# More pairs computed with the batch on partitions, fewer sums on ScalarE, and top layers placed in waits

## The edit

Far steps now also exist for pairs 8 and 9 against the features of pairs 12 to 15 (read from `raw`, as gathered) in every block, and in the first block for pairs 4 to 7 against pairs 8 to 15 as well. The near steps of these pairs are dropped: a block has 68 near steps in place of 76, the first block 36. Of a far step's sixteen sums ScalarE takes ten in place of twelve (eight in the first block), VectorE the others, in more than one instruction where the columns of `cz` don't adjoin. The schedule may place pieces of the top layers where TensorE would wait for gathered rows. Gathers of a block's pairs 4 to 15 now also wait until the block before has finished the new far steps. The first block's sums need a fifth chunk of the first top layer.

```diff
-ACT_SEGS = 12
-CROSSES = [(PAIRS - KEPT) * s for s in SUBS]
+ACT_SEGS = [8, 10, 10, 10, 10]
+MIRROR = [[(8, 3), (9, 3)] for t in range(BLOCKS)]
+MORE = [(n, g) for g in (2, 3) for n in range(4, 8)]
+MIRROR[0] = MIRROR[0] + MORE
+FAR = []
+for t in range(BLOCKS):
+    steps = [(n, 0) for n in range(KEPT, PAIRS)]
+    if t:
+        at = steps.index((11, 0)) + 1
+        steps = steps[:at] + MIRROR[t] + steps[at:]
+    else:
+        steps = sorted(steps + MIRROR[t], key=lambda step: max(step[0], 4 * step[1] + 3))
+    FAR.append([(n, g, s) for n, g in steps for s in range(SUBS[t])])
+FARS = [len(steps) for steps in FAR]
...
+def needs(far):
+    return max(far[0], 4 * far[1] + 3 if far[1] else 0) + 1
...
-    more = [(m, n) for m in (range(n) if n < KEPT else range(KEPT, n))]
+    more = [(m, n) for m in (range(n) if n < KEPT else range(KEPT, n)) if (m, n // 4) not in MIRROR[1]]
+    if n // 4 == 2:
+        more.sort(key=lambda step: step[0] < 8)
...
+NEAR_OF = [[p for p in range(len(NEAR)) if NEAR[p][0] is None or (NEAR[p][0], NEAR[p][1] // 4) not in MIRROR[t]]
+           for t in range(BLOCKS)]
...
+        def make(where):
+            nonlocal pe, act
+            pieces.setdefault(where, []).append(todo.pop(0))
+            pe += max(3.412 * WIDE[t - 1] / PARTS[t - 1] / BANK, 1.5) + 0.4
+            act = max(act, pe) + 0.2 + WIDE[t - 1] / PARTS[t - 1] / 1200
...
+                while todo and crossed and pe + 1.5 < landed[len(turned)]:
+                    make((t, i, 0))
                 turn((t, i, 0))
...
-                    elif n >= KEPT and r >= RAWS:
-                        pool.wait_ge(x_turned, raw_pair(r - RAWS) + 1)
+                    if n >= KEPT and t >= 1:
+                        pool.wait_ge(x_turned, t * PAIRS + n - (3 if n >= 8 else 7))
+                    if n == KEPT and t >= 1 and MIRRORED[t - 1]:
+                        pool.wait_ge(prods_ready, MIRRORED[t - 1])
...
-                    for k, c in enumerate(Z_ORDER):
-                        last = layer1(t, o, c, bank, h) if o < H1 // P else layer2(t, o - H1 // P, k, bank, h)
+                    for c in z_order(t) if o < H1 // P else range(H1 // P):
+                        last = layer1(t, o, c, bank, h) if o < H1 // P else layer2(t, o - H1 // P, c, bank, h)
...
-                for e in range(ACT_SEGS):
+                for e in range(ACT_SEGS[t]):
                     c = cz_cols(t, k)[e]
-                    one = cprods_segs(CSTART[t] + k, e, e + 1)
+                    one = cprods_segs(FSTART[t] + k, e, e + 1)
                     last = nc.scalar.activation(one, one, ACT.Copy, accum_out=cz[:, c:c + 1])
...
-                by = kept[t % 2][:, s * KEPT_COLS:(s + 1) * KEPT_COLS]
+                if g:
+                    dve.wait_ge(x_ready, t * PAIRS + 4 * g + 4)
+                c = (s if t or g == 0 else g - 1) * KEPT_COLS
+                by = (raw if g else kept[t % 2])[:, c:c + KEPT_COLS]
...
+                cols = cz_cols(t, k)
+                e = ACT_SEGS[t]
+                while e < SEGS:
+                    more = next(m for m in range(SEGS - e, 0, -1) if cols[e + m - 1] - cols[e] == m - 1)
+                    last = nc.vector.tensor_reduce(
+                        cz[:, cols[e]:cols[e] + more],
+                        cprods_segs(FSTART[t] + k, e, e + more).rearrange("p (a n) -> p a n", n=D),
+                        AXIS.X, ALU.add)
+                    e += more
+                last.then_inc(dve_summed, 1)
```

More of the change, by code:

```diff
@@ L43 @@
     GROUP += [n] * len(more)
-NEARS = len(NEAR)
-OWN_AT = [NEAR.index((None, g)) for g in range(4)]
-STEPS = [NEARS + c for c in CROSSES]
+NEAR_OF = [[p for p in range(len(NEAR)) if NEAR[p][0] is None or (NEAR[p][0], NEAR[p][1] // 4) not in MIRROR[t]]
+           for t in range(BLOCKS)]
+NEARS = [len(steps) for steps in NEAR_OF]
+OWN_AT = [[steps.index(NEAR.index((None, g))) for g in range(4)] for steps in NEAR_OF]
+STEPS = [NEARS[t] + FARS[t] for t in range(BLOCKS)]
 START = [sum(STEPS[:t]) for t in range(BLOCKS + 1)]
-CSTART = [sum(CROSSES[:t]) for t in range(BLOCKS + 1)]
-CROSS_COL, NEAR_COL, CHUNK_COL = {}, [], []
+NSTART = [sum(NEARS[:t]) for t in range(BLOCKS + 1)]
+FSTART = [sum(FARS[:t]) for t in range(BLOCKS + 1)]
+FAR_COL, NEAR_COL, CHUNK_COL = {}, {}, []
 col = 0
@@ L56 @@
     if n >= KEPT:
-        CROSS_COL[n] = col
+        FAR_COL[n, 0] = col
         col += KEPT_COLS
-    for p in range(NEARS):
-        if GROUP[p] == n:
-            NEAR_COL.append(col)
+    for p in range(len(NEAR)):
+        if GROUP[p] == n and (NEAR[p][0] is None or (NEAR[p][0], n // 4) not in MIRROR[0]):
+            NEAR_COL[p] = col
             col += P
+for g in (2, 3):
+    CHUNK_COL.append(col)
+    for m in sorted(m for m, k in MIRROR[0] if k == g):
+        FAR_COL[m, g] = col
+        for k in range(4):
+            if (m, 4 * g + k) in NEAR:
+                NEAR_COL[NEAR.index((m, 4 * g + k))] = col + k * P
+        col += KEPT_COLS
 CHUNK_COL.append(col)
@@ L68, with row_of, z_order @@
 RAWS = 4
-ROUNDS = NEARS // 2
 BURST = 4
-BURSTS = NEARS // BURST
-CHUNK_ROUNDS = [16, 16, 6]
-SUMMED = len(CHUNK_ROUNDS)
+ROUNDS = [n // 2 for n in NEARS]
+RSTART = [sum(ROUNDS[:t]) for t in range(BLOCKS + 1)]
+BURSTS = [n // BURST for n in NEARS]
+SUMMED = 3
 CHUNKS = SUMMED + 1
-CHUNK_END = [sum(CHUNK_ROUNDS[:c + 1]) for c in range(SUMMED)]
+def row_of(p):
+    return p // 2 // 16, p // 2 % 16
+CHUNK_END = [[sum(row_of(steps[2 * r])[0] <= c for r in range(ROUNDS[t])) for c in range(SUMMED)]
+             for t, steps in enumerate(NEAR_OF)]
+for steps in NEAR_OF:
+    for r in range(len(steps) // 2):
+        p, q = steps[2 * r:2 * r + 2]
+        assert row_of(p)[0] == row_of(q)[0] and (p + q) % 2
 DENSE = 16
 DENSE_ROW = P - DENSE
-CROSS_ROWS = [r for r in range(DENSE_ROW) if r % 32 >= 2 * CHUNK_ROUNDS[-1]]
+FAR_ROWS = [r for r in range(DENSE_ROW) if r % 32 >= 2 * (row_of(len(NEAR) - 1)[1] + 1)]
+assert len(FAR_ROWS) == SEGS * (4 + len(MIRROR[1]))
 Z_ORDER = [0, 1, 3, 2]
+def z_order(t):
+    return Z_ORDER if t else Z_ORDER + [CHUNKS]
 MLPS = H1 // P + H2 // P + 1
@@ L92, with z_place @@
 FIRST_LAYER = [TOPS[t] + H1 // P * PARTS[t] for t in range(BLOCKS)]
-def chunk_of(r):
-    c = next(c for c in range(SUMMED) if r < CHUNK_END[c])
-    return c, r - (CHUNK_END[c] - CHUNK_ROUNDS[c])
+def z_place(n, g):
+    if (n, g) in MORE:
+        at = SEGS * MORE.index((n, g))
+        return CHUNKS, list(range(at, at + SEGS))
+    if g or n < 8:
+        at = SEGS * (4 + MIRROR[1].index((n, g)) if g else n - KEPT)
+        return 2, FAR_ROWS[at:at + SEGS]
+    return CHUNKS - 1, list(range(SEGS * (n - 8), SEGS * (n - 7)))
+THIRD = [max(k for k, (n, g, s) in enumerate(FAR[t]) if z_place(n, g)[0] == 2) + 1 for t in range(BLOCKS)]
 def schedule():
     order, turns, pieces, cross, sums, waiting = [], {}, {}, {}, {}, 0
-    reduce = (64 * (SEGS - ACT_SEGS) + 150) / 960
     pool, pe, dve, act = 4.0, 0.0, 0.0, 0.0
-    turned, landed, left_done, acc_done, to_sum = [], [], [], [], []
+    turned, landed, left_done, acc_done, to_sum, mirrored = [], [], [], [], [], {}
     def land(g):
@@ L113, in land @@
         t, n = divmod(g, PAIRS)
[L114 to L117, removed]
+        if t and n >= KEPT:
+            pool = max(pool, turned[g - 4 if n >= 8 else g - 8])
+            if n == KEPT:
+                pool = max(pool, mirrored.get(t - 1, 0))
         pool += 2.5 * SUBS[t]
@@ L144, in schedule @@
         crossed = t == 0
-        spread = (BURSTS - 1) / len(todo) if len(todo) > H1 // P + MLPS else 0
+        spread = (BURSTS[t] - 1) / len(todo) if len(todo) > H1 // P + MLPS else 0
         last, since = {}, -9
+        reduce = (64 * (SEGS - ACT_SEGS[t]) + 150) / 960
+        last_near, last_far = {}, {}
+        for j, p in enumerate(NEAR_OF[t]):
+            for n in range(4 * NEAR[p][1], 4 * NEAR[p][1] + 4) if NEAR[p][0] is None else NEAR[p]:
+                last_near[n] = j
+        for k, (n, g, s) in enumerate(FAR[t]):
+            last_far[n] = k
+        def make(where):
[3 more added lines that the diff above has]
+            act = max(act, pe) + 0.2 + WIDE[t - 1] / PARTS[t - 1] / 1200
         def may_turn():
@@ L154, in may_turn @@
             n = g % PAIRS
[L155 to L158, removed]
+            free = near > last_near[n] and far > last_far.get(n, -1)
+            return g // PAIRS == t + 1 and free and len(here) > last.get(n, 0) + 3 and pe > landed[g] + 1
         for i in range(STEPS[t]):
             ready = len(turned) - t * PAIRS
[L162 to L165, removed]
+            can_near = near < NEARS[t] and ready > GROUP[NEAR_OF[t][near]]
+            can_far = far < FARS[t] and ready >= needs(FAR[t][far])
+            due = far * (NEARS[t] - 7) < (near - 7) * FARS[t]
+            while not (can_near or can_far) or not can_near and near < NEARS[t] \
                     and (near < 7 or pe > landed[len(turned)] + 1):
```

(150 more changed lines are left out.)

62 lines of the change are left out of this document (29 added, 33 removed).

## The program it belongs to

```python
e = jnp.stack([tbl_0[ids[:, 0]], ..., tbl_31[ids[:, 31]]], axis=1)      # 2048 x 32 x 64
idx_i, idx_j = np.triu_indices(32, k=1)                                 # 496 pairs of features
left = jnp.einsum('bpd,pde->bpe', e[:, idx_i, :], W)
z = jnp.sum(left * e[:, idx_j, :], axis=-1)                             # 2048 x 496
h = jnp.concatenate([z, dense_ctx], axis=1)                             # 2048 x 512
h = jnp.maximum(h @ W_top1 + b_top1, 0.0)                               # 512 wide
h = jnp.maximum(h @ W_top2 + b_top2, 0.0)                               # 256 wide
y = h @ W_top3
```

## The kernel as it stood

| what | value |
|---|---|
| time, median of 3 runs | 814.46 us |
| profiled execution: its own time, its span | 815.4 us, 813.6 us |
| TensorE matmuls, busy | 776.4 us (95% of the span) |
| VectorE, busy | 643.8 us (79%) |
| ScalarE, busy | 621.6 us (76%) |
| GpSimd, busy | 484.6 us (60%) |
| chain that ended last, by engine | PE 84%, DVE 5%, ACT 5% |
| 90 to 100 us: PE, DVE, ACT busy, granted clock | 7.72, 1.91, 0.48 us, 0.66 |
| 300 to 426 us: PE, DVE, ACT busy | 125.78, 114.02, 113.22 us |
| first transpose of `cz` for the first block (L553) | 86.4 us |

### Its profile

How to read it: one execution, slowest core, us unless ns; L and a number is a source line. 1 busy time by engine, 2 the same in 40 slices (tenths; PEclk the granted TensorE clock), 3 DMA queues, 4 the chain that set the end, 5 groups by cost and what they waited for, 6 DMA issues and landing times.

```text
span 813.6 us, 16402 instructions
## 1 busy us (share of the span) xinstructions
PE 776.4 (95%) x4592; PEld 324.5 (40%) x4592; DVE 643.8 (79%) x765; ACT 621.6 (76%) x4756; POOL 484.6 (60%) x516
## 2 busy tenths in 40 slices
PE   2888889999999999999999999999999999999998
PEld 1455334443433343333334443443334443434333
DVE  1677478889987778999987878888987888898960
ACT  1557197688966869999877969889885969889782
POOL 6767777777777777777777777776277740000000
PEclk9999899999999999999999999999999999999999
DMA  4771211111122111112122121112022110001000
GB/s 135 230 223 34 48 47 27 46 29 48 27 53 54 27 43 37 29 27 55 27 54 53 27 54 28 27 27 54 8 54 52 28 44 1 2 2 29 0 2 1
DMA packets 27292, 36.46 MB, mean 45 GB/s; under 512 B 10592, under 2 KB 13840, under 8 KB 27072
## 3 DMA queue, kind: packets, MB, share of 16 engines
q0 software_dynamic: 16384, 16.81, 9.2%
q1 hardware_dynamic: 10528, 18.50, 7.6%
q10 hardware_dynamic: 288, 0.10, 0.0%
HBM read 26.97 MB, written 0.01 MB: 33 GB/s over the span
## 4 chain that ended last, share of the span: by engine, by line
PE 84%; DVE 5%; ACT 5%; issue 2%; POOL 2%; DMA 1%; DVEq 0%; POOLq 0%; ACTq 0%
PE left L512 29%; PE left L526 20%; PE z_sum L543 17%; PE side L567 6%; PE side L490 4%; ACT cprods L668 4%; DVE cprods L765 3%; PE side L571 3%; PE left L503 2%; PE left L567 2%; POOL raw L455 2%; DVE prods L756 1%; DMA raw<-in_tbl,idx 1%; PE left L571 1%; PE left L513 1%
## 5 line engine op out<-in xcount | busy, mean ns | idle before, releaser
L668 ACT ACTIVATE cprods<-cprods 128x64 f32<-128x64 f32 x2304 | 551.7, 245 | 32.0 <-DVE cprods L765 31.9
L455 POOL DMA_INDIRECT raw<-in_tbl,idx x384 | 363.2, 946 | 135.7 <-issue 114.9
L668 ACT ACTIVATION_READ_ACCUMULATOR cprods<-cprods 128x1 f32 x2304 | 439.7, 191 | 0.0
L756 DVE TENSOR_TENSOR prods<-left,x 128x1024 f32<-128x1024 f32 (+2 forms) x360 | 351.9, 1004 | 78.4 <-PE left L513 70.0
L512 PE MATMUL left<-x,w 64*128 64x512 f32 (+2 forms) x720 | 308.0, 530 | 6.0 <-DVE cprods L765 5.0
L513 PE MATMUL left<-x,w 64*128 64x512 f32 (+2 forms) x720 | 308.3, 531 | 0.0
L765 DVE TENSOR_TENSOR cprods<-left,kept 128x1024 f32<-128x1024 f32 x192 | 233.5, 1219 | 59.8 <-PE left L527 55.7
L526 PE MATMUL left<-w,x 64*128 64x512 f32 x384 | 207.0, 623 | 5.8 <-DVE cprods L765 4.0
L527 PE MATMUL left<-w,x 64*128 64x512 f32 x384 | 207.5, 624 | 0.0
L512 PEld LDWEIGHTS left<-x,w 64*128 64x128 f32 x720 | 118.8, 189 | 159.9 <-issue 88.0
L543 PE MATMUL z_sum<-prods,sel 128*32 128x512 f32 (+2 forms) x1520 | 152.1, 518 | 0.0
(11 more groups left out here) (36 smaller groups left out, 253.0 us busy)
## 6 DMA issues: line engine op xcount, KB each, us to landing
raw<-in_tbl,idx POOLq DMA_INDIRECT x384
mixed<-x SPq DMA_DIRECT2D x48, 128.0 KB
kept<-in_tbl,idx POOLq DMA_INDIRECT x128, 2.4
w<-in_w_pairs SPq DMA_DIRECT2D x2, 896.0 KB
mixed<-x SPq DMA_DIRECT2D x16, 96.0 KB
w<-in_w_pairs SPq DMA_DIRECT2D x2, 640.0 KB, 3.8
w<-in_w_pairs SPq DMA_DIRECT2D x1, 1024.0 KB, 7.8
w<-in_w_top SPq DMA_DIRECT2D x1, 1024.0 KB
```

The source lines that it names most:

```text
L455: pool.indirect_dma_start(rows, None, tables[2 * n + h], bass.IndirectOffsetOnAxis(ap=idx[:, i:i + 1], axis=0),).then_inc(landed, 16)
L668: last = nc.scalar.activation(one, one, ACT.Copy, accum_out=cz[:, c:c + 1])
L756: nc.vector.tensor_tensor(prods_both(q, wide), left_both(u, wide), by, ALU.mult).then_inc(prods_ready, 1)
```

## On the chip

Run time went up by 1.3%.

The changed kernel takes 825.29 us (median of 4 runs, 822.74 to 826.07) against 814.39 us: a ratio of 1.0134, 95% interval 1.0121 to 1.0147. It is 10.9 us slower, above the forecast range.

What follows compares the result with a forecast made beforehand. TensorE was taken to set the pace from about 120 us on. About 6.5 us from its steps and 4.6 us from top layers made 11 us off, 3 us taken back for VectorE: 806.5 us, range 798 to 816 us.

Steps and rivals of the forecast that it cites:

- That TensorE sets the pace from 120 us to the end: From about 120 us to the end: TensorE's groups leave almost no idle time between 300 and 426 us.
- The term for VectorE's cost: Full blocks: VectorE's work rises from 170 to 181 us of about 193; 3 us taken back for stretches without top layers.
- The rival that the forecast named: Three full blocks: VectorE, in order, three `left` buffers deep, adds 4 us each, ending at 820 us; slower overall had 0.17.
- The savings, the second step: Blocks two to five and moved top layers: about 6.5 us and 4.6 us, together 11 us off the path.
- TensorE's saving per block: Eight near steps (1.28 us) become far ones (1.07 us): 1.7 us less per full block, 1.5 us in the 384-row block.
- The gain of the top layers in waits: First block's top layers: 4.6 us running after 130 us, when TensorE is full, move into the earlier gap waiting for gathers.
- The first block: Ten far steps replace 40 small near ones; little gain expected, since finishing earlier lengthens the wait for gathers after it.

## Looking back

### Why the prediction was wrong

**The main cause.** VectorE's added sums made the kernel slower. With two of the six segment sums that VectorE now takes per far step left out in blocks two to five, and everything else of the change in place, the kernel took 813.84 us against 825.29 us: 11.5 us, and the loss to the kernel before is 10.9 us. Two of ScalarE's ten sums left out gave only 2.6 us. TensorE's clock is not the cause: the one execution of the changed kernel with a mean granted clock of 1.000 took 822.74 us, still over 8 us more than the kernel before.

**That TensorE sets the pace from 120 us to the end** was right for the kernel before and wrong for the one after. In the fourth block (measured from one block's transposes of `cz` to the next one's) TensorE was busy for 186.1 of 187.1 us before, and for 184.7 of 188.4 us after, with VectorE up from 158.8 to 167.8 us.

**The term for VectorE's cost was mis-sized, and this is the first of two steps that failed.** The forecast saw VectorE's work go from 170 to 181 us in a block "that lasts about 193 us" and took back 3 us in all, for stretches without top layers as in the third block. A full block (512 rows) lasted 183 to 187 us, not 193: windows of 194 us had been taken for blocks. The rise of VectorE's work was right in size (11 us forecast by durations, 9.0 us of busy time). But it fell on an engine with less slack than was thought, and cost 6.1, 3.6 and 4.4 us in the three full blocks, by the kernel with two sums left out (5.1 us for the third, if the 1.0 us that its second block was longer is taken off). The rival that the forecast named, VectorE as the limit through all three full blocks at 4 us each, is close to what happened (6.1, 1.3 and 3.9 us over the blocks before). It gave 820 us, and deserved the larger chance.

**VectorE is full between the top layers' pieces, not over a whole block.** From the last top-layer piece in the third block to about 1 us before that block's end it was busy for 96.7 of 102.5 us before the change, and for 94.9 of 95.0 us after. Before and then after (PE, PEld, DVE, ACT, POOL busy, granted clock, DMA share, GB/s):

```profile
319.50:422.00 102.50, 102.28 (x548) 34.94 (x548) 96.68 (x108) 94.15 (x742) 77.49 (x83) 1.00 0.16 38
```

```profile
331.00:426.00 95.00, 94.14 (x483) 31.22 (x484) 94.87 (x104) 86.59 (x684) 65.02 (x69) 1.00 0.15 36
```

Over the fourth block, in which such pieces run, it was busy for 167.8 of 188.4 us (89%). It takes the `left` buffers in order, three deep, and what it idles behind a piece it can't use later. One such place in the changed kernel, after 11 us in which VectorE had no idle time:

```profile
449.71 1.99 PE L654 MATMUL side<-z,w 128*128 128x256 f32 x8
450.69 1.22 DVE L847 TENSOR_TENSOR prods<-left,x 128x1024 f32<-128x1024 f32 x1
452.92 1.23 DVE L859 TENSOR_TENSOR cprods<-left,kept 128x1024 f32<-128x1024 f32 x1 [1.01 <-PE left L611]
```

The Trainium skill's page "Perfetto Trace Analysis", section "Identifying the Most-Contended Engine", names the engine with the highest occupancy as the one to improve, and warns that TensorE's matmul busy share isn't a good measure of how close a kernel is to roofline. This trace agrees that the share misleads: TensorE stood at 98% of the fourth block, yet taking 6.2 us from VectorE at 89% shortened the block by 3.6 us, and TensorE's busy time fell by 2.8 us for the same instructions.

**It is the two parts together.** With the old steps in blocks two to five and ten sums on ScalarE, VectorE was busy for 165.2 us of the fourth block and the block took 186.3 us, 0.8 us less than with twelve sums; TensorE showed no idle time there. With the new steps and twelve sums ScalarE became the limit, and the kernel took 904.54 us. The new steps move summing from TensorE to two engines that were near their own limits. That the amount of VectorE's work is not all of it was seen with its sums in another order, one of three in the middle of a burst of far steps and the rest at its end: 830.84 us with nearly the same busy time. Why that order is worse was not settled.

**The savings, the second step, failed too.** The forecast took 11 us off the path for TensorE's shorter steps and the moved top layers. With two of VectorE's sums left out the kernel was level with the one before the change (813.84 against 814.39 us). So of the 18.8 us between the forecast and the result, about 8.5 us are VectorE's term (11.5 us where 3 were taken back), and about 10 us are savings that did not reach the end. The split is rough: in that kernel TensorE still idled for 8.9 us in wait for VectorE in the three full blocks.

**TensorE's saving per block** was right by its busy time and came only in part as time. 1.7 us were forecast for each full block. TensorE's busy time in the fourth and fifth fell by 1.4 and 1.6 us. With VectorE eased, these blocks were 2.3 and 0.5 us shorter than before the change, and the third was no shorter.

**The gain of the top layers in waits came, and was given back.** 4.6 us were forecast. Against the kernel without that placing (827.76 us) the second block gained 5.2 us, and the third lost 4.0 us. Beginning earlier, the third waited for gathered rows, and after that wait TensorE's granted clock stood at 0.50, the lower of its two levels, for 3 us. The forecast let the saving count to the end and had no term for gathers that come no sooner: from 76 us on GpSimd issues one every 1.25 us without a pause, and the first gather for the third block started at 166.5 us in the changed kernel and at 166.3 us before.

**The first block** was forecast to bring little. It ended 4.7 us earlier, and the second block ended only 1.6 us earlier, so most of it was lost there. TensorE's wait for gathered rows in the second block shows one reason, and the greater length of the sums behind it (2.57 us, with the granted clock at 0.50 from 220 us on; 1.50 us at full clock) another:

```profile
218.25 0.66 PE L573 MATMUL side<-ident,raw 128*128 128x128 f32 x4 [2.43 <-DMA raw<-in_tbl,idx]
218.83 2.57 PE L630 MATMUL z_sum<-prods,sel 128*32 128x384 f32 x16
```

### What to carry to other kernels

When work moves from the busiest engine to the second busiest, measure the second one's slack in the stretch itself, between a block's own beginning and end, and ask who waits for whom there: 13 us of waiting in 126 was about all the room that VectorE had, and an engine at 89% of a block can be full in the stretches that count. A busy share can hide waits where records overlap. A saving ahead of a stretch that waits for transfers lasts only as long as the transfers come sooner too. To test which of several coupled engines holds the chain, leave out a little of one engine's work at a time, with the order kept.

### What was not expected of the hardware

VectorE's records overlap: products of 1.22 us follow each other every 1.13 us (469.93 us after 468.80 us), so counts times durations overstate its load; 170 us by that sum were 158.8 us of busy time in the fourth block.

Two more sums per far step on ScalarE, twelve for ten, cost 79 us over the kernel with the new steps, though ScalarE was busy for only 178.0 of 215.1 us of the fourth block. It waited there for 29.7 us for TensorE's transposes and top layers, while VectorE waited for 34.7 us for ScalarE's sums: engines that wait for each other in turn slowed down together before this one was full.
